# A decoder in six stages on one core: one block with semaphore waits at the stage changes, where all engines met before

## The chip, the cores and the metric

The kernel runs on one core of one Trainium2 chip. A core has five engines, each with its own stream of instructions: TensorE (PE, matrix products; its weight loads are shown apart as PEld), VectorE (DVE), ScalarE (ACT), GpSimd (POOL) and SyncE (SP, which here issues transfers and handles semaphores). They are tied together by semaphores alone. The metric is device time of the program in microseconds; times within a profile count from the start of its span.

## The reference

The input x has 64 rows of 128 tokens with 128 channels. Six residual updates run one after another: an attention and a cross attention, a quantised feed-forward part, a second attention and cross attention, and a mixture of eight experts.

```python
x = x + _L0_attn_ref(_layernorm(x, axis=-1), L0_attn_w_q, L0_attn_w_k, L0_attn_w_v, L0_attn_w_o)
x = x + _L0_xattn_ref(_layernorm(x, axis=-1), ctx_1024, ctx_1024, fside_BxSxS2_0, mask_BxSxS2_ik1, ...)
x = x + _L0_ffn_ref(_layernorm(x, axis=-1), L0_ffn_gate_w, L0_ffn_up_w, L0_ffn_down_w, ...)
x = x + _L1_attn_ref(_layernorm(x, axis=-1), L1_attn_Wk, L1_attn_bk, ...)
x = x + _L1_xattn_ref(_layernorm(x, axis=-1), ctx_1024, L1_xattn_qkv_w, ...)
x = x + _L1_ffn_ref(_layernorm(x, axis=-1), L1_ffn_router_w, L1_ffn_router_b, L1_ffn_w_c_fc, ...)
return x
```

The last update has three weight tensors of 2 MB each: `w_c_fc` and `w_gate` (8 experts x 128 x 512) and `w_c_proj` (8 x 512 x 128), all float32.

## The kernel before

x stays in on-chip memory for the whole program (`core.x`, shown as x_resident). `prepare` loads and folds the weights; then come six functions, one for each update: `l0_attention`, `l0_cross`, `l0_ffn`, `l1_attention`, `l1_cross`, `moe`. In the traces their tiles begin with a_, x_, f_, a_, x_ and m_. A stage works on 16 quads of four batch rows each. Every engine has its own program for the stage, written by hand as a list of segments; `segments` and `wide_segments` write the first segments out, then a loop (`Fori`) over twelve, then the last ones, so that several quads are under way at once. A stage's last instruction on a quad is DVE's residual addition into x, which raises the stage's semaphore `x_out`.

Each stage is a block of its own (`nc.Block()`): at its end all engines meet. `end_pass` (L74) makes them meet a second time, POOL clears the semaphores of the stage, and they meet again. `start_pass` (L67) then raises each counted semaphore of the next stage by one, shared out over the five engines in turn, and there is a fourth meeting. Only then does any engine enter the next stage. A DVE wait for the last residual rows stands at the end of each of the first five stages.

The stages take their tiles from the same on-chip memory, and the tiles are given back at a stage's end. The tiles `w_fc`, `w_gate` and `w_proj` are the exception: they are made after l0_cross and kept until moe. SP loads them as the first thing in l0_ffn (L1600 to L1603), each raising `core.experts_in` by 16. In this kernel the one wait for that semaphore is TensorE's in moe (L2955).

In l0_ffn the work of one quad passes to and fro: DVE's statistics, POOL's `roots` (f_ve, f_lower, f_rstd, f_shift, L1758 to L1767), ACT's `normalise` (f_xn), DVE's maxima and scales (f_amax to f_inv), POOL's `scale_input` (f_xa), and on to TensorE. Each engine takes its instructions in order.

Of the kernel before, what the change touches and what calls it, by code (L numbers as in the profile page):

```python
# [14 lines left out]
N_EXPERT = 8  # L15
CAPACITY = 38

P = 128
C = 128
QUAD = 4  # L20
# [3 lines left out]
UNIT = STEP // STREAMS  # L24
# [18 lines left out]
class Core:  # L43


    def __init__(self, nc, ctx, n_batch):
        self.nc, self.ctx, self.n_batch = nc, ctx, n_batch
        self.pass_sems, self.counted = [], []

        self.loop_end = (n_batch // PER_ITER - 1) * STEP + 2  # L50
# [16 lines left out]
    def start_pass(self):  # L67

        for k, sem in enumerate(self.counted):
            (self.nc.vector, self.nc.scalar, self.nc.gpsimd, self.nc.tensor, self.nc.sync)[k % 5].sem_inc(sem, 1)  # L70
        self.nc.all_engine_barrier()
        self.counted = []

    def end_pass(self):  # L74

        self.nc.all_engine_barrier()
        self.nc.clear_and_free_semaphores(self.pass_sems)
        self.nc.all_engine_barrier()
        self.pass_sems = []
# [127 lines left out]
def segments(engine, n_quads, segment):  # L207


    fixed = lambda t: Quad(1 + UNIT * t, t % 2)  # L210
    n_loops = (n_quads - 4) // 2
    segment(None, fixed(0), None, fixed(1))
    segment(fixed(0), fixed(1), None, fixed(2))
    with engine.Fori(1, 2 + (n_loops - 1) * 2 * UNIT, 2 * UNIT) as i:
        for t in (1, 2):
            q = [Quad(i + UNIT * (t + d), (t + d) % 2) for d in (-1, 0, 1, 2)]
            segment(q[1], q[2], q[0], q[3])
    done = 1 + 2 * n_loops
    for t in range(done, n_quads + 1):
        q = [fixed(t + d) if t + d < n_quads else None for d in (-1, 0, 1, 2)]  # L220
        segment(q[1], q[2], q[0], q[3])


def wide_segments(engine, n_quads, segment, ahead=3):


    roles = range(-1, ahead + 1)

    def fixed(t):
        segment(*[Quad(1 + UNIT * (t + d), (t + d) % 2) if 0 <= t + d < n_quads else None for d in roles])  # L230

    for t in range(-ahead, 1):
        fixed(t)
    n_loops = (n_quads - 1 - ahead) // 2
    with engine.Fori(1, 2 + (n_loops - 1) * 2 * UNIT, 2 * UNIT) as i:
        for t in (1, 2):
            segment(*[Quad(i + UNIT * (t + d), (t + d) % 2) for d in roles])
    for t in range(1 + 2 * n_loops, n_quads + 1):
        fixed(t)
# [42 lines left out]
def l0_attention(core, psum):  # L282
# [3 lines left out]
    nc = core.nc  # L286
# [11 lines left out]
    with ExitStack() as ctx:  # L298
# [32 lines left out]
        core.start_pass()  # L331
        block = ctx.enter_context(nc.Block())
# [8 lines left out]
        def _(dve):  # L341
            def statistics(q):
                if isinstance(q.at, int) and q.at == 1:
                    dve.wait_ge(core.x_first, 16)
                if isinstance(q.at, int) and q.at == 1 + 2 * UNIT:
                    dve.wait_ge(core.x_in, 16 * (core.n_batch // PER_ITER - 1))
                ln.statistics(dve, q, lambda b: quad_cols(core, q, b))
# [114 lines left out]
            dve.wait_ge(sem["x_out"], 1 + UNIT * N_QUADS)  # L462

        @block.gpsimd
        def _(pool):
            def mask(q, m):
# [36 lines left out]
        def _(act):  # L503
            def tanh(q, m, before):
# [72 lines left out]
        def _(pe):  # L577
            def turn_input(q):
# [158 lines left out]
    core.end_pass()  # L737
# [58 lines left out]
def prepare(core, psum, inp):  # L796
# [301 lines left out]
    core.end_pass()  # L1098


def l0_cross(core, psum, inp):
# [10 lines left out]
    with ExitStack() as ctx:  # L1112
# [28 lines left out]
        core.start_pass()  # L1141
        block = ctx.enter_context(nc.Block())

        @block.sync
        def _(sp):
            rows = lambda name, t: inp[name].rearrange("b s d -> s b d")[:, t * QUAD:(t + 1) * QUAD, :]
# [16 lines left out]
        def _(pe):  # L1163
            def turn_input(q):
# [141 lines left out]
        def _(act):  # L1306
            def context_copy(q, h):
# [97 lines left out]
        def _(pool):  # L1405
            def gates(q, n, before):
# [38 lines left out]
            segments(pool, N_QUADS, segment)  # L1445

        @block.vector
        def _(dve):
            def statistics(q, c):
# [92 lines left out]
            dve.wait_ge(sem["x_out"], 1 + UNIT * N_QUADS)  # L1542
        core.ctx = outer
    core.end_pass()


def l0_ffn(core, psum, inp):
# [12 lines left out]
    with ExitStack() as ctx:  # L1560
# [34 lines left out]
        core.start_pass()  # L1595
        block = ctx.enter_context(nc.Block())

        @block.sync
        def _(sp):
            sp.dma_start(core.w_fc[:], inp["L1_ffn_w_c_fc"].rearrange("e c h -> c e h")).then_inc(core.experts_in, 16)  # L1600
# [5 lines left out]
        def _(pe):  # L1606
            def turn_input(q):
# [82 lines left out]
        def _(act):  # L1690
            def normalise(q, k):
# [66 lines left out]
        def _(pool):  # L1758
            def roots(q):
# [63 lines left out]
            wide_segments(pool, N_QUADS, segment)  # L1823

        @block.vector
        def _(dve):
            def statistics(q):
# [124 lines left out]
            dve.wait_ge(sem["x_out"], 1 + UNIT * N_QUADS)  # L1952
        core.ctx = outer
    core.end_pass()


def l1_attention(core, psum):
# [3 lines left out]
    with ExitStack() as ctx:  # L1961
# [19 lines left out]
        core.start_pass()  # L1981
        block = ctx.enter_context(nc.Block())

        @block.tensor
        def _(pe):
            def turn_input(q):
# [57 lines left out]
        def _(act):  # L2044
            def turned(q, j, dst, ready, used):
# [47 lines left out]
        def _(pool):  # L2093
            def roots(q):
# [36 lines left out]
            wide_segments(pool, N_QUADS, segment)  # L2131

        @block.vector
        def _(dve):
            def statistics(q, h):
# [72 lines left out]
            dve.wait_ge(sem["x_out"], 1 + UNIT * N_QUADS)  # L2208
        core.ctx = outer
    core.end_pass()  # L2210


def l1_cross(core, psum, inp):
# [12 lines left out]
    with ExitStack() as ctx:  # L2226
# [31 lines left out]
        core.start_pass()  # L2258
        block = ctx.enter_context(nc.Block())

        @block.sync
        def _(sp):
            for t in range(N_QUADS):
# [7 lines left out]
        def _(pe):  # L2271
            def turn(q, bank, src, ready, done):
# [221 lines left out]
        def _(act):  # L2494
            def evacuate(q, dst, bank, ready, used, done):
# [126 lines left out]
        def _(pool):  # L2622
            def roots(q, k):
# [67 lines left out]
            segments(pool, N_QUADS, segment)  # L2691

        @block.vector
        def _(dve):
            def statistics(q, k, source):
# [120 lines left out]
            dve.wait_ge(sem["x_out"], 1 + UNIT * N_QUADS)  # L2816
        core.ctx = outer
    core.end_pass()


def moe(core, psum, inp, out):
# [17 lines left out]
    with ExitStack() as ctx:  # L2839
# [36 lines left out]
        core.start_pass()  # L2876
        block = ctx.enter_context(nc.Block())
# [10 lines left out]
        def _(pe):  # L2888
            def turn_input(i, s):
# [125 lines left out]
        def _(act):  # L3015
            def input_copy(i, s):
# [76 lines left out]
        def _(pool):  # L3093
            pool.memset(comb[:, :, SLOTS:], 0.0)
# [6 lines left out]
        def _(dve):  # L3101
            link = lambda ins: chain.link(dve, ins)
# [125 lines left out]
    core.end_pass()  # L3228


def decoder(nc, inp, out, n_batch, const_place):

    with ExitStack() as ctx:
# [8 lines left out]
        l0_attention(core, psum)  # L3242
        l0_cross(core, psum, inp)

        core.w_fc = core.sb("w_fc", [P, N_EXPERT, 4 * P])
        core.w_gate = core.sb("w_gate", [P, N_EXPERT, 4 * P])
        core.w_proj = core.sb("w_proj", [P, N_EXPERT, 4, C])
        l0_ffn(core, psum, inp)
        l1_attention(core, psum)
        l1_cross(core, psum, inp)  # L3250
        moe(core, psum, inp, out)
# [19 lines left out]
```

## Time and profile before

| | us |
|---|---|
| median of 3 runs (2282.25 to 2297.09) | 2290.37 |
| the profiled execution | 2291.06 |
| its span, first to last instruction | 2289.0 |
| PE busy in the span | 1809.8 |
| DVE busy | 1725.6 |
| ACT busy | 1455.0 |
| POOL busy | 1212.8 |

The rows further down come from views of this one execution. A row of the timeline reads: start, busy time, engine, line, operation, output and input tiles, number of instructions, and in brackets how long the engine sat idle before it and what released it. An engine name with a q (SPq, POOLq) is its queue: instructions that only issue transfers or handle semaphores and branches. A row of the table by stretches gives each engine's busy time, the mean granted TensorE clock (1.00 is 2.4 GHz, 0.50 is 1.2 GHz), the mean busy share of the 16 DMA engines and what they moved.

### The profile page before, as it was taken

The page shows a single profiled execution, that of the slowest core. Times are in us where ns is not written, and L with a number is a line of the kernel's source. Part 1 is how long each engine was busy: PE and PEld are TensorE (multiplying, and loading weights), DVE is VectorE, ACT ScalarE, POOL GpSimd, SP SyncE. Part 2 cuts the span into 40 slices and gives each one's busy share as a digit, 9 for nine tenths or more (in the row PEclk, how much of TensorE's full clock was granted, in tenths as well). Part 3 has the DMA queues.
Part 4 walks back from the last instruction along what each step waited for, and adds up shares of the span by engine and source line. Part 5 has one row for each costly group of instructions (what it writes and reads, how often), then busy time and mean ns, then how long its engine had stood idle before and what let it go on. Part 6 is the DMA issues. An engine that isn't in the chain of part 4 may idle for free. (4 is left out here: it accounts for less than half of the span.)

```text
span 2289.0 us, 51098 instructions
## 1 busy us (share of the span) xinstructions
PE 1809.8 (79%) x16165; PEld 1325.4 (58%) x16174; DVE 1725.6 (75%) x4051; ACT 1455.0 (64%) x2603; POOL 1212.8 (53%) x1170
## 2 busy tenths in 40 slices
PE   2777777699999953454478689999958999999998
PEld 2555555366666641222245467777745777777776
DVE  4899997488898859999868568888846665666653
ACT  1788888477777744555445368777725666666665
POOL 2556566388888866888767458888840000000000
PEclk7799999699999985555589789999979999999999
DMA  5000000111101021000000000000000000000000
GB/s 144 1 1 0 0 0 2 31 24 25 30 22 29 19 78 34 0 0 0 1 1 0 12 7 9 8 6 6 1 1 1 10 9 9 0 9 9 9 9 10
DMA packets 63115, 32.46 MB, mean 14 GB/s; under 512 B 27736, under 2 KB 59568, under 8 KB 63024
## 3 DMA queue, kind: packets, MB, share of 16 engines
q1 hardware_dynamic: 60576, 30.42, 5.0%
q10 hardware_dynamic: 2448, 0.90, 0.2%
q8 instruction: 47, 0.77, 0.1%
q14 instruction: 44, 0.36, 0.1%
HBM read 27.12 MB, written 4.19 MB: 14 GB/s over the span
## 5 line engine op out<-in xcount | busy, mean ns | idle before, releaser
L3189 DVE SCALAR_TENSOR_TENSOR m_z<-psum,bias_col,m_hb 128x304 f32<-128x304 f32 x256 | 135.1, 532 | 145.1 <-ACT m_hb L3034 136.8
L182 POOL TENSOR_SCALAR mln_ve<-mln_mv 128x4 f32<-128x4 f32 x16 | 3.8, 238 | 432.2 <-DVE mln_mv L160 432.2
L3034 ACT ACTIVATE m_hb<-psum,bias_col 128x304 f32<-128x304 f32 x256 | 131.3, 513 | 140.3 <-PE psum L2930 137.7
L2933 PE MATMUL psum<-m_xt,w_gate 128*128 128x304 f32 x512 | 174.3, 422 | 7.6 <-DVE m_z L3189 7.2
L1412 POOL TENSOR_TENSOR x_gated<-x_score,x_gate 128x1232 f32<-128x1232 f32 x64 | 168.6, 2635 | 12.5 <-ACT x_score L1347 9.5
L2930 PE MATMUL psum<-m_xt,w_fc 128*128 128x304 f32 x512 | 174.2, 422 | 0.6 <-ACT m_xt L3026 0.6
L2942 PE MATMUL psum<-m_hid,w_proj 128*128 128x304 f32 x512 | 170.2, 419 | 0.0
L470 POOL TENSOR_SCALAR_AFFINE_SELECT a_prob<-a_prob 128x1024 f32<-128x1024 f32 x128 | 137.8, 1100 | 51.2 <-ACT a_prob L515 50.5
L1354 ACT COPY x_pT<-psum 77x512 f32<-77x512 f32 x256 | 136.0, 582 | 44.7 <-PE psum L1225 43.2
L1419 POOL TENSOR_TENSOR x_gated<-x_gated,x_rden 128x1232 f32<-128x1232 f32 x64 | 143.9, 2249 | 35.7 <-DVE x_rden L1498 30.6
L509 ACT ACTIVATE a_prob<-psum 128x1024 f32<-128x1024 f32 x128 | 129.7, 1031 | 51.0 <-PE psum L619 30.4
L1225 PE MATMUL psum<-const,x_gated 128*77 128x128 f32 x1024 | 138.3, 279 | 5.1 <-POOL x_gated L1419 2.9
L1225 PEld LDWEIGHTS psum<-const,x_gated 128*77 128x77 f32 x1024 | 115.9, 149 | 40.0 <-issue 21.0
L515 ACT ACTIVATE a_prob<-a_prob 128x1024 f32<-128x1024 f32 x128 | 134.7, 1070 | 0.1
L2933 PEld LDWEIGHTS psum<-m_xt,w_gate 128*128 128x128 f32 x512 | 96.0, 190 | 46.6 <-DVE m_z L3189 14.8
L3041 ACT ACTIVATE m_hid<-m_z 128x304 f32<-128x304 f32 x256 | 114.8, 449 | 9.3 <-DVE m_z L3189 8.8
L2942 PEld LDWEIGHTS psum<-m_hid,w_proj 128*128 128x128 f32 x512 | 96.7, 190 | 32.6
L1620 PE MATMUL psum<-wq,f_xqT 128*128 128x512 bf16 x64 | 38.0, 593 | 93.5 <-DVE f_h L1848 65.8
L1480 DVE TENSOR_REDUCE x_mx<-psum 128x16 f32<-128x1232 f32 x64 | 91.7, 1433 | 22.1 <-PE psum L1213 21.5
L1492 DVE TENSOR_REDUCE x_den<-x_score 128x16 f32<-128x1232 f32 x64 | 91.3, 1427 | 15.9 <-ACT x_score L1347 15.9
L2930 PEld LDWEIGHTS psum<-m_xt,w_fc 128*128 128x128 f32 x512 | 90.1, 190 | 22.6 <-ACT m_xt L3026 1.0
L1486 DVE TENSOR_TENSOR x_score<-psum,x_mx 128x1232 f32<-128x1232 f32 x64 | 92.1, 1438 | 5.0 <-DVE x_mx L1480 1.1
(405 smaller groups left out, 5525.2 us busy)
## 6 DMA issues: line engine op xcount, KB each, us to landing
x_ctx<-in_ctx_dram SPq DMA_DIRECT2D x32, 154.0 KB
x_mask<-in_mask_BxSxS_ik_dram SPq DMA_DIRECT2D x64, 77.0 KB, 2.6
x_resident<-in_x_dram SPq DMA_DIRECT2D x8, 512.0 KB, 7.5
out_dram<-x_resident SPq DMA_DIRECT2D x8, 512.0 KB, 3.2
x_gate<-in_fside_BxSxS_dram SPq DMA_DIRECT2D x16, 154.0 KB, 2.5
w_fc<-in_L_ffn_w_c_fc_dram SPq DMA_DIRECT2D x1, 2048.0 KB, 9.1
w_gate<-in_L_ffn_w_gate_dram SPq DMA_DIRECT2D x1, 2048.0 KB, 14.2
const<-in_const_dram SPq DMA_DIRECT2D x1, 607.0 KB, 6.1
```

Of the source, the lines that this page charges most:

```text
L470: pool.affine_select(out=v, in_=v, compare_op=ALU.is_ge, fill=0.0, base=0, pattern=[[0, 8], [1, P]], channel_multiplier=-1).then_inc(sem[" ...
L509: act.activation(prob[:, m % RING, :], psum[:, b0:b0 + 2, :].rearrange("p g t -> p (g t)"), ACT.Tanh, scale=S_SCALE).then_inc(sem["tanh"], UH)
L515: act.activation(v, v, ACT.Exp, scale=CAP).then_inc(sem["p"], UH)
L1225: ins = pe.transpose(psum[0:NCTX, TURN + j % 2, g * P:(g + 1) * P], gated[:, n % 2, at:at + NCTX], core.ident)
L1354: act.copy(pT[0:NCTX, n % 2, j, :], psum[0:NCTX, TURN + j % 2, :]).then_inc(sem["pT"], 1)
L1412: pool.tensor_tensor(heads(gated[:, n % 2, :]), heads(score[:, n, :]), bc(gate[q.s][:, n, :], 1, H), ALU.mult).then_inc(sem["gated"], UB)
L1419: pool.tensor_tensor(g, g, bc(rden[:, n % 2, :], 2, NCTX), ALU.mult).then_inc(sem["weighted"], UB)
L2930: pe.matmul(psum[:, 2 + k % 2, 0:N * K], core.w_fc[:, e, f * P:(f + 1) * P], rhs, start=True, stop=True).then_inc(sem["h_ps"], PER_STEP)
L2933: pe.matmul(psum[:, 4 + k % 2, 0:N * K], core.w_gate[:, e, f * P:(f + 1) * P], rhs, start=True, stop=True).then_inc(sem["g_ps"], PER_STEP)
L2942: ins = pe.matmul(psum[:, 6 + e % 2, 0:N * K], core.w_proj[:, e, f, :], hid[:, k % 4, :], start=(f == 0), stop=(f == NF - 1))
L3034: act.activation(hb[:, k % 2, :], psum[:, 2 + k % 2, 0:N * K], ACT.Identity, bias=bias[:, fcb + k:fcb + k + 1]).then_inc(sem["h"], PER_STEP)
L3189: dve.scalar_tensor_tensor(out=z[:, k % 2, :], in0=psum[:, 4 + k % 2, 0:N * K], scalar=bias[:, gb + k:gb + k + 1], in1=hb[:, k % 2, :], op ...
```

## The change

All six stages now stand in one block, so that the meeting at each block's end is gone, and with it the three meetings in `end_pass` and `start_pass`. An engine enters a stage by two waits: for `ready`, which SP raises after it has made all the starting increments of the stage's semaphores, and for the full count (257) of the `x_out` of the stage before. The semaphores of a stage are cleared during the next stage: POOL does it after its loop (`clear_old`) and raises `cleared`, for which SP waits before it makes the increments of the stage after. In l0_ffn POOL gets one more wait, for the three expert loads. `meet_and_clear`, with the meetings, is left after `prepare` and at the very end.

```diff
-    def start_pass(self):
-        for k, sem in enumerate(self.counted):
-            (self.nc.vector, self.nc.scalar, self.nc.gpsimd, self.nc.tensor, self.nc.sync)[k % 5].sem_inc(sem, 1)
+    def start_pass(self, block):
+        counted, self.counted = self.counted, []
+        @block.sync
+        def _(sp):
+            if self.n_cleared:
+                sp.wait_ge(self.cleared, self.n_cleared)
+            for sem in counted:
+                sp.sem_inc(sem, 1)
+            sp.sem_inc(self.ready, 1)
+        self.n_ready += 1
+
+    def end_pass(self, x_out):
+        self.old_sems, self.pass_sems, self.x_before = self.pass_sems, [], x_out
+
+    def clear_old(self, pool, x_out):
+        pool.wait_ge(x_out, 1 + UNIT)
+        self.nc.clear_and_free_semaphores(self.old_sems)
+        pool.sem_inc(self.cleared, 1)
+        self.n_cleared, self.old_sems = self.n_cleared + 1, []
+
+    def meet_and_clear(self):
         self.nc.all_engine_barrier()
-        self.counted = []
-
-    def end_pass(self):
-
+        self.nc.clear_and_free_semaphores(self.old_sems + self.pass_sems)
         self.nc.all_engine_barrier()
-        self.nc.clear_and_free_semaphores(self.pass_sems)
-        self.nc.all_engine_barrier()
-        self.pass_sems = []
+        self.old_sems, self.pass_sems = [], []
...
-        core.start_pass()
-        block = ctx.enter_context(nc.Block())
+        x_before = core.x_before
+        core.start_pass(block)
+        ready = core.n_ready
...
         @block.tensor
         def _(pe):
+            pe.wait_ge(core.ready, ready)
+            pe.wait_ge(x_before, core.x_all)
...
-            wide_segments(pool, N_QUADS, segment)
+            pool.wait_ge(core.experts_in, 3 * 16)
+            wide_segments(pool, N_QUADS, segment, after_loop=lambda engine: core.clear_old(engine, sem["x_out"]))
...
-            dve.wait_ge(sem["x_out"], 1 + UNIT * N_QUADS)
         core.ctx = outer
-    core.end_pass()
+    core.end_pass(sem["x_out"])
...
+        with nc.Block() as block:
+            l0_attention(core, psum, block)
+            l0_cross(core, psum, inp, block)
...
+            moe(core, psum, inp, out, block)
+        core.meet_and_clear()
```

The two entry waits are the same in every stage and on every engine, but for l0_attention (only `ready`), SP (only `x_out`) and SP in moe (neither). The change moves instructions at the stage changes alone. On DVE, at the end of l0_attention, the rows before are these; a semaphore's number that is used again goes by its first name, and a0_x_out is l0_attention's residual count.

```order
L408 TENSOR_TENSOR x_resident<-x_resident,psum 128x512 [waits a0_o_ps]
L298 UNCONDITIONAL_BRANCH [waits a0_x_out]
L1447 UNCONDITIONAL_BRANCH [waits barrier_Pool_Activation_PE_DVE_SP_release]
L1453 BN_STATS x_stats<-x_resident 128x6 x4
L1456 MEMSET x_spare 128x1 [waits a0_o_ps]
L1458 BN_AGGR x_mv<-x_stats 128x2 x4
```

And in the changed kernel:

```order
L434 TENSOR_TENSOR x_resident<-x_resident,psum 128x512 [waits a0_o_ps]
L1483 UNCONDITIONAL_BRANCH
L1491 BN_STATS x_stats<-x_resident 128x6 [waits a0_x_out,ready]
L1491 BN_STATS x_stats<-x_resident 128x6 x3
L1494 MEMSET x_spare 128x1 [waits x0_stats]
L1496 BN_AGGR x_mv<-x_stats 128x2 x4
```

One of two branches and the meetings between them are gone; the wait for the residual rows stands at the first statistics.

On POOL, at the change from l0_cross (x_gated) to l0_ffn (f_ and after), the rows before are these; L77 is the clearing, and su_w_in is the number that l0_ffn uses for the finished statistics.

```order
L1419 TENSOR_TENSOR x_gated<-x_gated,x_rden 128x1232 [waits su_rowT,su_wq_ready]
L1112 UNCONDITIONAL_BRANCH
L77 ISA [waits barrier_Pool_Activation_PE_DVE_SP_gather]
L1757 UNCONDITIONAL_BRANCH [waits barrier_Pool_Activation_PE_DVE_SP_gather]
L1761 TENSOR_SCALAR f_ve<-f_mv 128x4 [waits su_w_in]
L1762 TENSOR_SCALAR f_lower<-f_mv 128x4
L1765 TENSOR_TENSOR f_rstd<-f_ve,minus_half 128x4 [waits su_small_in,su_consts]
L1767 TENSOR_TENSOR f_shift<-f_lower,f_rstd 128x4 [waits su_raw_in]
L1773 TENSOR_TENSOR f_xa<-f_xn,f_inv 128x512 [waits su_T_copied,su_max_bc,su_consts]
```

And in the changed kernel:

```order
L1455 TENSOR_TENSOR x_gated<-x_gated,x_rden 128x1232 [waits x0_rden,x0_gated]
L1800 UNCONDITIONAL_BRANCH
L1806 TENSOR_SCALAR f_ve<-f_mv 128x4 [waits experts_in,x0_x_out,su_w_in,ready]
L1807 TENSOR_SCALAR f_lower<-f_mv 128x4
L1810 TENSOR_TENSOR f_rstd<-f_ve,minus_half 128x4 [waits su_small_in,su_consts]
L1812 TENSOR_TENSOR f_shift<-f_lower,f_rstd 128x4 [waits su_raw_in]
L1818 TENSOR_TENSOR f_xa<-f_xn,f_inv 128x512 [waits su_T_copied,su_max_bc,su_consts]
```

The clearing is gone from here, and the first f_ve waits for the expert loads as well.

The clearing now stands later on POOL, at the end of l0_ffn's loop (L258 is the loop's branch, L91 the clearing):

```order
L1827 TENSOR_TENSOR f_xq<-f_xqn,f_sc 128x512 [waits su_scaled,su_ident16]
L258 REGISTER_ALU
L258 COMPARE_AND_BRANCH
L91 ISA [waits f0_x_out]
L1843 TENSOR_TENSOR f_hq<-f_hqn,f_sc 128x1024 [waits a0_chain,a0ln_mv_done]
```

It has come in right behind the loop's branch, ahead of the last four segments.

## Rows read from the trace of the kernel before

**Rows 1.** The timeline at the start and the five stage changes.

```profile
38.78 0.87 DVE L258 BATCH_NORM_STATS2 a0ln_stats<-x_resident 128x6 f32<-128x128 f32 x4 [4.30 <-PEq L71]
...
421.59 0.69 DVE L408 TENSOR_TENSOR x_resident<-x_resident,psum 128x512 f32<-128x512 f32 x1 [3.63 <-PE psum L656]
...
425.00 0.87 DVE L1453 BATCH_NORM_STATS2 x_stats<-x_resident 128x6 f32<-128x128 f32 x4 [2.73 <-PEq L71]
...
840.85 0.69 DVE L1503 TENSOR_TENSOR x_resident<-x_resident,psum 128x512 f32<-128x512 f32 x1 [11.57 <-PE psum L1249]
...
844.69 0.29 DVE L1948 COPY psum<-b_s_down 128x128 f32<-128x128 f32 x1 [3.15 <-PEq L71]
...
1150.84 0.75 DVE L1913 SCALAR_TENSOR_TENSOR x_resident<-psum,alpha,x_resident 128x512 f32<-128x512 f32 x1 [6.77 <-PE psum L1633]
...
1154.39 0.87 DVE L2140 BATCH_NORM_STATS2 a_stats<-x_resident 128x6 f32<-128x128 f32 x4 [2.80 <-PEq L71]
...
1295.98 0.69 DVE L2185 TENSOR_TENSOR x_resident<-x_resident,psum 128x512 f32<-128x512 f32 x1 [2.99 <-issue]
...
1300.64 1.34 DVE L2807 MEMSET x_v<- 128x1536 f32 x1 [3.98 <-PEq L71]
...
1700.74 0.69 DVE L2775 TENSOR_TENSOR x_resident<-x_resident,x_w 128x512 f32<-128x512 f32 x1 [1.49 <-issue]
...
1704.52 0.87 DVE L155 BATCH_NORM_STATS2 mln_stats<-x_resident 128x6 f32<-128x128 f32 x4 [3.09 <-PEq L71]
```

**Rows 2.** Lines 77 (whole span) and 70 (1296 to 1304, SP): durations, first and last start.

```profile
L77 POOLq EVENT_SEMAPHORE_RANGE_CLEAR  x7: 178/244/391, 36.7 to 2288.5; - x7
...
L70 SPq EVENT_SEMAPHORE  x12: 17/17/17, 1298.1 to 1299.1; - x12
```

**Rows 3.** Busy times by stretch: the stage l0_ffn (PE, PEld, DVE, ACT, POOL, clock, DMA).

```profile
844.70:1151.60 306.90, 135.09 (x695) 71.82 (x704) 275.97 (x546) 151.98 (x257) 225.75 (x208) 0.51 0.06 21
```

**Rows 4.** The timeline at the start of l0_ffn.

```profile
844.65 0.37 SPq L1600 DMA_DIRECT2D w_fc<-in_L_ffn_w_c_fc_dram  x1
...
845.87 4.56 SPq L1602 DMA_DIRECT2D w_proj<-in_L_ffn_w_c_proj_dram  x1
...
846.57 0.23 POOL L1761 TENSOR_SCALAR f_ve<-f_mv 128x4 f32<-128x4 f32 x1 [12.27 <-DVE f_mv L1834]
...
848.25 0.20 POOL L1767 TENSOR_TENSOR f_shift<-f_lower,f_rstd 128x4 f32<-128x4 f32 x1
848.49 1.65 ACT L1697 ACTIVATE f_xn<-x_resident,f_shift,f_rstd 128x128 f32<-128x128 f32 x4 [9.09 <-POOL f_shift L1767]
```

**Rows 5.** Transfers by line: the third expert load, from issue to landing in us.

```profile
w_proj<-in_L_ffn_w_c_proj_dram SPq DMA_DIRECT2D x1, 0.5 KB, 20.4
```

**Rows 6.** Busy times by stretch of 5 us (columns as in rows 3).

```profile
845.00:850.00 5.00, 0.00 (x0) 0.00 (x0) 1.32 (x10) 1.51 (x4) 1.67 (x4) 0.50 0.71 240
850.00:855.00 5.00, 0.00 (x0) 0.00 (x0) 3.81 (x19) 0.41 (x2) 1.29 (x2) 0.50 1.03 376
855.00:860.00 5.00, 0.61 (x4) 0.34 (x4) 2.84 (x7) 2.36 (x6) 3.10 (x5) 0.50 1.06 359
860.00:865.00 5.00, 2.25 (x4) 0.52 (x5) 3.43 (x17) 3.36 (x5) 2.73 (x5) 0.50 1.01 277
865.00:870.00 5.00, 2.37 (x8) 0.66 (x7) 4.90 (x8) 3.31 (x7) 1.67 (x2) 0.50 0.03 8
```

**Rows 7.** Line 70 on SP, 36 to 40: its starting increments for l0_attention.

```profile
L70 SPq EVENT_SEMAPHORE  x6: 17/17/17, 37.5 to 37.8; - x6
```

**Rows 8.** Line 235 on POOL, 1152 to 1297: the loop's branches in l1_attention.

```profile
L235 POOLq COMPARE_BRANCH  x6: 40/45/54, 1189.1 to 1267.6; - x6
```

**Rows 9.** Busy times by stretch around the entry of l0_cross (columns as in rows 3).

```profile
415.00:420.00 5.00, 2.70 (x27) 1.80 (x28) 1.44 (x5) 0.59 (x1) 0.45 (x1) 0.92 0.00 0
420.00:425.00 5.00, 1.48 (x7) 1.18 (x6) 0.69 (x1) 0.00 (x0) 0.00 (x0) 0.50 0.00 0
425.00:450.00 25.00, 14.44 (x58) 7.04 (x58) 11.75 (x34) 8.60 (x18) 7.97 (x14) 0.50 0.31 71
```

## Prediction: what bounds the kernel, and what the change does to it

> **What bounds the kernel now.** I read the granted time by stage first, then the timeline at each change of stage, then the queue instructions inside those changes, and last the start of the stage l0_ffn, because the change touches that start in a second way. The reader is to see that a change of stage is a short hole in which no engine computes, and that holes are all the change can take away.
>
> The six stages run strictly one after another. Between the last residual addition of a stage and the first instruction of the next, the vector engine (DVE) stands still: 421.59 + 0.69 = 422.28 to 425.00 is 2.72 us into l0_cross, 841.54 to 844.69 is 3.15 into l0_ffn, 1151.59 to 1154.39 is 2.80 into l1_attention, 1296.67 to 1300.64 is 3.97 into l1_cross, 1701.43 to 1704.52 is 3.09 into moe [rows 1]. That is 15.7 us of a span of 2289.0, or 0.7%. It bounds what the removed meetings can give. Inside a hole stand four meetings of all engines, one clearing of semaphores on POOL (0.18 to 0.39 us, [rows 2]) and the starting increments of the next stage's semaphores. They are shared out over five engines, and where there are many they cost most: SP's own 12 take from 1298.1 to 1299.1 [rows 2], in the longest of the holes.
>
> The stage l0_ffn is bound by DVE: 275.97 us busy of 306.90, and the granted TensorE clock there is 0.51, its lower level of 1.2 GHz nearly all through [rows 3]. Its first quad is a serial chain: DVE's statistics, POOL's four small instructions from 846.57 to 848.45, ACT's normalising from 848.49, then DVE again [rows 4]. While this goes on, three expert weights are loaded. SP issues the first at 844.65 and the last at 845.87; the last lands 20.4 us later, at 866.27 [rows 4, 5]. The DMA engines stay full until about 865 (share 1.03, 1.06, 1.01, then 0.03), and 240, 376, 359 and 277 GB/s over 5 us each make 6.26 MB, the three loads together [rows 6]. In the kernel before nothing of l0_ffn waits for them; the only wait is TensorE's in moe, which begins at 1704.52 [rows 1].
>
> **The change part by part.** First, the meetings go. The engines still enter a stage only when all residual rows are written, so nothing of a stage begins before the old one's last addition; only the hole shrinks. What is left in it is one semaphore wait. The nearest row is a hand-over between engines: POOL's shift ends at 848.45 and ACT begins at 848.49 [rows 4], so 0.04 us; with a branch before it I take 0.1 us. Four of the holes then give 2.72 + 2.80 + 3.97 + 3.09 - 0.4 = 12.2 us. The bounds are 12.6 (nothing left) and 11.4 (0.3 us left each time, three times what I take).
>
> Second, POOL gets a new wait in l0_ffn: `pool.wait_ge(core.experts_in, 3 * 16)` ahead of its first instruction. The order of instructions shows it on the first f_ve row of POOL. Behind it on POOL stands all that POOL does in the stage, and f_shift, which ACT's first instruction needs; DVE, in order, stands behind that ACT result after its first statistics, and TensorE behind them. So the first quad can't pass until the loads have landed. SP issues the first load at 841.54 + 0.1 = 841.64, 3.0 us earlier than 844.65, as its own wait is for the same residual rows. If the loads keep their length they have landed at 866.27 - 3.0 = 863.3. POOL began at 846.57 [rows 4], and now begins at 863.3: l0_ffn moves back by 16.7 us, where its hole alone would have given 3.05. Since the stage is bound by an engine that is busy 90% of it [rows 3] and the delay comes before the first quad, I see no place where it could be made up. Bounds: not below 3.0 us of gain (the wait costs nothing), and 16.3 to 16.7 if the loads end at 865.9 or 866.3. I take 16.7, since the trace times this very transfer.
>
> The Trainium skill, page "DMA: Bandwidth & Descriptors", section on the anatomy of one DMA, gives a fit of about 2.0 us plus the bytes over 436 GB/s, for the other issuing path. By this page an estimate for 6.29 MB is 16.4 us, not the 21.6 from first issue to last landing that the trace has; POOL's delay would be about 11.5 us and the sum below about +1.2. The trace disagrees (277 GB/s in the last 5 us), so its own duration is used.
>
> Third, the starting increments all move to SP. For the first stage they lie on the path: 32 of them, counted from the names in `sems`, where five engines made 6 or 7 each. SP's six took 37.5 to 37.8, 0.06 each [rows 7]; its twelve took 0.09 each [rows 2]. So 32 end at 39.4 to 40.4, where DVE began at 38.78 [rows 1]: 0.6 to 1.6 us lost, and I take 1.2. For the later stages SP does them while the stage before still runs. It first waits for POOL's clearing, which stands behind POOL's loop. The tightest case is l1_attention, whose loop on POOL ends at 1267.6 [rows 8], 29 us before the stage ends; l1_cross has 62 increments, 62 x 0.09 = 5.6 us. So they are covered with 23 us to spare; without that cover they cost up to 5.6 there.
>
> Fourth, the clearing on POOL is now amid work, four times 0.18 to 0.39 us [rows 2]. Other engines wait for POOL only at times; from 0 to 1.6 us, I take 0.5. The final clearing takes two sets of semaphores instead of one: 0.2. No matmul, no transfer and no arithmetic is added or taken away.
>
> Sum: -12.2 + 16.7 + 1.2 + 0.5 + 0.2 = +6.4 us. The profiled execution itself took 2291.06 us, 2.1 more than its span, so 2297.5 by its measure. It stands 0.7 above the median of the runs shown, 2290.37, from which the sum gives 2296.8. I forecast 2297 us, 0.3% slower, which a measurement of this kernel, good to about 1%, can't tell from no change.
>
> **The rivals.** One, the expert wait is hidden, or is satisfied early. Then l0_ffn gains its 3.05 us too: -12.2 - 3.05 + 1.9 = -13.4, or 2277 us. For it: POOL is not the busiest engine in the stage (225.75 us of 306.90, [rows 3]). Against it: 6.26 MB must land, and POOL's first result is needed 2 us after it begins. 0.10.
>
> Two, slower: the increments are not covered. If POOL's clearing came only with its last work of a stage, SP would make 43, 32, 62 and 38 increments (l0_ffn to moe) after it, on the path. At 0.09 each that is 15.8 us, and with four clearings of 0.4 it is 17.4; added to the sum it gives 2314 us. It decides from the point where POOL reaches the clearing less than the increments' own length (2.9 to 5.6 us) before the last addition. Against it stand the 29 us [rows 8] and the order, in which the clearing follows right behind the loop's branch. 0.06.
>
> Three, a shorter hole keeps TensorE's clock up. Over 425 to 450 it is at 0.50 while TensorE is busy 14.44 us [rows 9]; at 2.4 GHz the half of that, 7 us, could go at most. If as much went at a second entry, that would be 2297 - 14 = 2283 us. Against it: the clock falls already in the slice 415 to 420 (0.92), ahead of the hole, with TensorE busy 2.70 of 5 us, and stands at 0.50 from 420 on [rows 9]. 0.06. The Trainium skill, page "TensorE: Matmul & The Clock Gate", part on the clock gate, has the idle engine fall to 1.2 GHz and return with activity; by that rule a shorter hole may help. This trace agrees on the fall, but puts it before the hole.
>
> **How the numbers follow.** My forecast has 0.74, rival one 0.10, two 0.06, three 0.06; 0.04 is left for what I don't see. The likeliest case alone spans 2290 to 2304: its terms' bounds make about -1.5 and +1.5, and the kernel's own runs lie between 2282.25 and 2297.09, some 7 us either side of their median. The range 2282 to 2306 keeps that case and rival three, and leaves out rivals one and two. Faster by over 1% (below 2267.5) none of the cases reaches: 0.03. Slower by over 1% (above 2313.3) only rival two does: 0.06. Within 1%: 0.91.
>
> **What would show it.** Right: DVE's first instruction of l0_cross, l1_attention, l1_cross and moe within 0.3 us of the last residual addition; in l0_ffn, POOL's first f_ve only when the third load has landed, about 21.6 us after the first was issued, with DVE idle some 20 us longer ahead of its first maxima (16.7 + 3.0); the length of each other stage within 2 us of before; DVE's first statistics of all about 1 us later. Wrong: f_ve soon after the statistics while the DMA engines are still full; holes of 2 us or more that are left, or end with a wait for `ready`; a stage entry with the clock at 1.00.

## The result, and the profile after

The changed kernel takes 2298.12 us, the median of 22 runs from 2293.17 to 2307.45, where the kernel before takes 2290.93 beside it (22 runs, 2282.25 to 2298.61). The ratio is 1.0032, with a 95% interval of 1.0020 to 1.0043: a little slower, by 4.6 to 9.9 us. The forecast was 2297. The profiled execution has a span of 2294.8 us, against 2289.0.

The timeline of the changed kernel at the start and at the five stage changes answers to [rows 1]. The columns are the start, the duration, the engine, the line and the operation; in brackets stands the idle time ahead and what ended it.

```profile
39.45 0.87 DVE L283 BATCH_NORM_STATS2 a0ln_stats<-x_resident 128x6 f32<-128x128 f32 x4 [4.88 <-SPq L80]
...
421.00 0.69 DVE L434 TENSOR_TENSOR x_resident<-x_resident,psum 128x512 f32<-128x512 f32 x1 [2.71 <-PE psum L684]
421.79 0.87 DVE L1491 BATCH_NORM_STATS2 x_stats<-x_resident 128x6 f32<-128x128 f32 x4
...
837.63 0.69 DVE L1541 TENSOR_TENSOR x_resident<-x_resident,psum 128x512 f32<-128x512 f32 x1 [11.58 <-PE psum L1281]
...
838.42 0.29 DVE L1996 COPY psum<-b_s_down 128x128 f32<-128x128 f32 x1
...
1165.54 0.75 DVE L1961 SCALAR_TENSOR_TENSOR x_resident<-psum,alpha,x_resident 128x512 f32<-128x512 f32 x1 [6.76 <-PE psum L1674]
1166.39 0.87 DVE L2196 BATCH_NORM_STATS2 a_stats<-x_resident 128x6 f32<-128x128 f32 x4
...
1306.44 0.69 DVE L2241 TENSOR_TENSOR x_resident<-x_resident,psum 128x512 f32<-128x512 f32 x1 [2.07 <-issue]
1307.59 1.34 DVE L2872 MEMSET x_v<- 128x1536 f32 x1 [0.46 <-DVE x_resident L2241]
...
1708.95 0.69 DVE L2840 TENSOR_TENSOR x_resident<-x_resident,x_w 128x512 f32<-128x512 f32 x1 [1.48 <-issue]
1709.75 0.87 DVE L176 BATCH_NORM_STATS2 mln_stats<-x_resident 128x6 f32<-128x128 f32 x4
```

The holes are gone. Into l0_cross, 421.00 + 0.69 = 421.69 to 421.79 leaves 0.10 us of 2.72; l0_ffn has 0.10 of 3.15, l1_attention 0.10 of 2.80, l1_cross 0.46 of 3.97, moe 0.11 of 3.09. Four entries show no waiting time in brackets at all. So the change does what its words say, and yet the kernel is not faster.

The time goes back at the start of l0_ffn. The timeline of the changed kernel there answers to [rows 4].

```profile
838.35 0.37 SPq L1639 DMA_DIRECT2D w_fc<-in_L_ffn_w_c_fc_dram  x1
...
839.56 4.46 SPq L1641 DMA_DIRECT2D w_proj<-in_L_ffn_w_c_proj_dram  x1
...
860.55 0.23 POOL L1806 TENSOR_SCALAR f_ve<-f_mv 128x4 f32<-128x4 f32 x1 [29.47 <-DMA w_proj<-in_L_ffn_w_c_proj_dram]
...
862.59 1.65 ACT L1740 ACTIVATE f_xn<-x_resident,f_shift,f_rstd 128x128 f32<-128x128 f32 x4 [26.40 <-POOL f_shift L1812]
864.35 0.69 DVE L1887 TENSOR_REDUCE f_amax<-f_xn 128x32 f32<-128x512 f32 x1 [24.21 <-ACT f_xn L1740]
```

Read the brackets from top to bottom: POOL waits for the transfer of w_proj, ACT waits for POOL, DVE waits for ACT. That is one wait seen on three engines. Its price isn't the 29.5 us in POOL's bracket, because POOL had nothing to do for some of that time. It is the delay of f_ve, counted from the end of the last residual addition: 841.54 to 846.57 is 5.03 us before, 838.32 to 860.55 is 22.23 after. The tile view of the changed kernel has the third load's time from issue to landing, which answers to [rows 5]:

```profile
DMA to landing us min/median/max: 20.7/20.7/20.7
```

839.56 + 20.7 = 860.26, and f_ve begins 0.3 us later. The busy times by stretch (PE, PEld, DVE, ACT, POOL, clock, DMA share, GB/s) answer to [rows 3] in the first line and to [rows 6] in the others.

```profile
838.40:1166.30 327.90, 134.62 (x695) 71.46 (x704) 276.13 (x546) 151.84 (x257) 225.41 (x208) 0.51 0.06 19
840.00:845.00 5.00, 0.00 (x0) 0.00 (x0) 0.13 (x3) 0.00 (x0) 0.00 (x0) 0.50 0.94 336
845.00:850.00 5.00, 0.00 (x0) 0.00 (x0) 0.00 (x0) 0.00 (x0) 0.00 (x0) 0.50 1.02 361
850.00:855.00 5.00, 0.00 (x0) 0.00 (x0) 0.00 (x0) 0.00 (x0) 0.00 (x0) 0.50 1.06 337
855.00:860.00 5.00, 0.00 (x0) 0.00 (x0) 0.00 (x0) 0.00 (x0) 0.00 (x0) 0.50 0.78 215
```

The stage has the same work as before (DVE 276.13 us, 275.97 in [rows 3]) in a stretch 21.0 us longer, and for 15 us in a row no engine computes at all. Even so the transfer is no faster than before, when DVE, ACT and POOL worked beside it [rows 6].

Stage by stage, the difference of the two spans is made up like this (measured: profiled execution after minus before).

| part | forecast | measured |
|---|---|---|
| start, to DVE's first statistics | +1.2 | +0.7 |
| four holes (into l0_cross, l1_attention, l1_cross, moe) | -12.2 | -11.8 |
| l0_ffn with its hole | +16.7 | +17.9 |
| clearing amid work, and at the end | +0.7 | not apart |
| work of l0_attention, l0_cross, l1_attention, l1_cross, moe with the end | 0 | -1.3, 0.0, -1.5, +1.3, +0.6 |
| sum | +6.4 | +5.8 (parts rounded) |

### The profile page after: what moved, and what is told of

Its sections match the earlier page's. It is cut to its first block and busy times, and to the rows that moved or that the text cites. A ratio compares the mean times of both kernels' runs of the same rounds, so it can differ in the third digit from the quotient of the medians.

```text
span 2294.8 us, 50892 instructions
## 1 busy us (share of the span) xinstructions
PE 1810.2 (79%) x16165; PEld 1326.9 (58%) x16174; DVE 1723.9 (75%) x4051; ACT 1453.6 (63%) x2603; POOL 1211.0 (53%) x1170
```

## The experiments

The theory: the wait for the expert loads costs what the holes give, and more; the increments of the later stages are covered. The rivals: the longer l0_ffn comes of the new way to enter a stage and not of that wait; the increments are free wherever they stand; the holes were long for the meetings and nothing else.

**The wait moved to the end of the loop (wait_late).** POOL waits for the loads only when its loop is done, ahead of the clearing.

```diff
-            pool.wait_ge(core.experts_in, 3 * 16)
-            wide_segments(pool, N_QUADS, segment, after_loop=lambda engine: core.clear_old(engine, sem["x_out"]))
+            def late(engine):
+                engine.wait_ge(core.experts_in, 3 * 16)
+                core.clear_old(engine, sem["x_out"])
+            wide_segments(pool, N_QUADS, segment, after_loop=late)
```

> The changed kernel with one edit: POOL's wait for the three expert loads in l0_ffn stands behind its loop, just ahead of the clearing, and no longer ahead of its first instruction. My theory (the wait at the head holds the whole first quad until the loads have landed, and all else of the change gains): f_ve begins about 2 us after l0_cross's last residual addition and no longer 22.2; l0_ffn, from that addition to its own last, lasts 307 us (before: 310.05, changed: 327.96); the whole 2277 to 2279 us, about 0.6% faster than before and 20 us faster than the changed kernel. Rival (the loss comes from the one block itself, such as late increments or clearings amid POOL's work, and only happens to fall into l0_ffn): l0_ffn stays above 320 us and the whole at 2290 or more.

Measured: 2273.7 us (median of 6), 0.9932 of the kernel before (0.9911 to 0.9952), some 3 us below what was expected. Four runs lie between 2271.31 and 2275.29 and two near 2284; the profiled execution is one of the two, 2284.15 us. The timeline of this kernel at the start of l0_ffn, with the stage's last addition:

```profile
843.52 0.69 DVE L1541 TENSOR_TENSOR x_resident<-x_resident,psum 128x512 f32<-128x512 f32 x1 [15.85 <-PE psum L1281]
...
845.45 4.74 SPq L1641 DMA_DIRECT2D w_proj<-in_L_ffn_w_c_proj_dram  x1
...
846.21 0.23 POOL L1806 TENSOR_SCALAR f_ve<-f_mv 128x4 f32<-128x4 f32 x1 [13.53 <-DVE f_mv L1885]
...
1151.19 0.75 DVE L1964 SCALAR_TENSOR_TENSOR x_resident<-psum,alpha,x_resident 128x512 f32<-128x512 f32 x1 [6.77 <-PE psum L1674]
```

and its busy times over the stage:

```profile
844.90:1152.60 307.70, 139.94 (x704) 71.77 (x704) 276.07 (x547) 152.57 (x258) 225.72 (x208) 0.51 0.06 21
```

f_ve starts 2.00 us after the last addition, while SP is still issuing w_proj. From last addition to last addition the stage takes 307.73 us instead of 327.97, so the wait's full price is 20.2 us; 3.05 of that the vanished hole pays for. The stage is as long as expected (307). The engines enter it here in the same new way, so the first rival falls.

**The wait alone, in the kernel before (before_wait).**

```diff
+            pool.wait_ge(core.experts_in, 3 * 16)
             wide_segments(pool, N_QUADS, segment)
```

> The kernel before with one line added: POOL waits for the three expert loads ahead of its first instruction in l0_ffn; meetings and blocks stay. My theory: f_ve begins when the third load has landed, 21.6 us after the first was issued, so some 19.7 us later than the statistics allow; l0_ffn 327 us and the whole 2307 to 2309. Rival (POOL is busy three quarters of the stage and catches up): l0_ffn within 3 us of 310, the whole 2291 to 2294.

Measured: 2309.79 us (median of 4), ratio 1.008 (1.006 to 1.010). The timeline of this kernel:

```profile
841.66 0.69 DVE L1503 TENSOR_TENSOR x_resident<-x_resident,psum 128x512 f32<-128x512 f32 x1 [16.03 <-PE psum L1249]
...
845.40 0.37 SPq L1600 DMA_DIRECT2D w_fc<-in_L_ffn_w_c_fc_dram  x1
...
867.74 0.23 POOL L1761 TENSOR_SCALAR f_ve<-f_mv 128x4 f32<-128x4 f32 x1 [37.09 <-DMA w_proj<-in_L_ffn_w_c_proj_dram]
...
1171.95 0.75 DVE L1914 SCALAR_TENSOR_TENSOR x_resident<-psum,alpha,x_resident 128x512 f32<-128x512 f32 x1 [6.77 <-PE psum L1633]
```

f_ve stands 22.3 us after the first issue, and from last addition to last addition (842.35 to 1172.70) l0_ffn takes 330.35 us where it took 310.05: +20.3 with all meetings in place. That is 3 us more than the 327 expected, and the whole lies just above the 2307 to 2309 expected; the rival, that POOL catches up, is far off. The same line, added or taken away, has the same price in both structures.

**A wait for one load of three (one_load).** The first load raises a semaphore of its own, and POOL waits for that alone; TensorE waits for both in moe.

```diff
-            sp.dma_start(core.w_fc[:], inp["L1_ffn_w_c_fc"].rearrange("e c h -> c e h")).then_inc(core.experts_in, 16)
+            sp.dma_start(core.w_fc[:], inp["L1_ffn_w_c_fc"].rearrange("e c h -> c e h")).then_inc(core.fc_in, 16)
...
-            pool.wait_ge(core.experts_in, 3 * 16)
+            pool.wait_ge(core.fc_in, 16)
...
-                pe.wait_ge(core.experts_in, 3 * 16)
+                pe.wait_ge(core.fc_in, 16)
+                pe.wait_ge(core.experts_in, 2 * 16)
```

> The changed kernel, but the first expert load (w_fc) raises a semaphore of its own, and POOL's wait at the head of l0_ffn is for that load alone; TensorE in moe waits for all three as before. My theory (the price is the time to the awaited landing, and follows it one for one): f_ve 9.7 us after the last residual addition of l0_cross instead of 22.2, l0_ffn 315.5 us, the whole about 2285.6, some 12.5 us under the changed kernel. Rival (the loss is not the wait but the transfers' being beside POOL's and DVE's work, or a fixed price of a wait for a transfer): l0_ffn 320 us or more, whole at or above 2290.

Measured: 2283.73 us (median of 10), ratio 0.9970 (0.9958 to 0.9982). The timeline of this kernel:

```profile
840.94 0.69 DVE L1541 TENSOR_TENSOR x_resident<-x_resident,psum 128x512 f32<-128x512 f32 x1 [15.90 <-PE psum L1281]
...
851.27 0.23 POOL L1806 TENSOR_SCALAR f_ve<-f_mv 128x4 f32<-128x4 f32 x1 [21.21 <-DMA w_fc<-in_L_ffn_w_c_fc_dram]
...
1156.25 0.75 DVE L1961 SCALAR_TENSOR_TENSOR x_resident<-psum,alpha,x_resident 128x512 f32<-128x512 f32 x1 [6.77 <-PE psum L1674]
```

f_ve now stands 9.64 us after the last addition, and the stage takes 315.37 us, both as expected. Compared with wait_late, f_ve is 7.64 us later and the stage 7.64 us longer. The delay passes into the stage one for one; nothing behind it makes it up.

**A wait for SP instead of for the data (sp_in).** POOL's wait has a purpose other than the data: behind its loop in this same stage POOL clears the semaphore for which SP waited at its entry, and the loads prove that SP is past that wait. SP can say so itself, ahead of the loads.

```diff
             sp.wait_ge(x_before, core.x_all)
+            sp.sem_inc(core.sp_in, 1)
...
-            pool.wait_ge(core.experts_in, 3 * 16)
+            pool.wait_ge(core.sp_in, 1)
```

> The changed kernel, but POOL's wait at the head of l0_ffn is for a semaphore that SP raises right after its own entry wait, ahead of the loads. It gives POOL the same order (SP has passed its wait before POOL clears that semaphore) and no wait for a transfer. My theory: f_ve 2.0 to 2.3 us after the last residual addition, l0_ffn 307 us, the whole 2277 to 2279, the same as with the wait behind the loop. Rival: as there, 2290 or more; or, if a wait at POOL's head itself costs, l0_ffn over 309 us.

Measured: 2278.55 us (median of 6), ratio 0.9952 (0.9935 to 0.9970). The timeline of this kernel:

```profile
837.37 0.69 DVE L1541 TENSOR_TENSOR x_resident<-x_resident,psum 128x512 f32<-128x512 f32 x1 [11.58 <-PE psum L1281]
...
840.06 0.23 POOL L1807 TENSOR_SCALAR f_ve<-f_mv 128x4 f32<-128x4 f32 x1 [9.24 <-DVE f_mv L1883]
...
1145.02 0.75 DVE L1962 SCALAR_TENSOR_TENSOR x_resident<-psum,alpha,x_resident 128x512 f32<-128x512 f32 x1 [6.77 <-PE psum L1675]
```

f_ve stands 2.00 us after the last addition, l0_ffn takes 307.71 us, and the bracket names DVE's statistics, as before the change. This keeps the order that the wait was for, at no cost that shows. Its interval overlaps that of wait_late (0.9911 to 0.9952 against 0.9935 to 0.9970), so which of the two is better stays open; both beat the kernel before and the changed one. Taking POOL's wait out with nothing in its place wasn't tried, since then nothing would order the clearing behind SP's wait.

**The changed kernel again (after_again)**, beside the three that follow, on the same chip as they.

> The changed kernel once more, beside the three below on one chip. Both theories: 1.002 to 1.0045 of the kernel before; in the profile, first instructions of DVE 0.1 us after the last residual addition at four stage changes (0.46 into l1_cross), and f_ve 22.2 us after it in l0_ffn.

Measured: 2295.09 us (median of 12), ratio 1.0019 (1.0005 to 1.0033), slower by 1.1 to 7.6 us than the kernel before beside it. f_ve stands 22.53 us after the last addition, and the holes are 0.10, 0.10, 0.10, 0.45 and 0.10.

**The increments put onto the path (late_inc).** SP makes them only when all residual rows are written.

```diff
                 sp.wait_ge(self.cleared, self.n_cleared)
+            if x_before:
+                sp.wait_ge(x_before, self.x_all)
             for sem in counted:
```

> The changed kernel, but SP waits for the last residual rows of a stage already ahead of the next stage's starting increments, so that these are no longer made while the old stage runs. It shows what the cover is worth. My theory (increments cost SP 0.06 to 0.09 us each and the engines wait for ready): holes of 2.0 to 2.9 us into l0_cross and l1_attention (32 increments each), 3.8 to 5.7 into l1_cross (62), 2.4 to 3.5 into moe (38), f_ve in l0_ffn 2.6 to 3.9 later (43); together 12 to 18 us more than the changed kernel, 2310 to 2316. Rival (an increment costs next to nothing and the price of a hole before was the meetings): holes stay under 1 us, the whole under 2302.

Measured: 2307.73 us (median of 4), ratio 1.0069 (1.0051 to 1.0088), 12.6 above after_again. The timeline of this kernel at the entry of l1_cross:

```profile
1311.34 0.69 DVE L2244 TENSOR_TENSOR x_resident<-x_resident,psum 128x512 f32<-128x512 f32 x1 [2.38 <-PE psum L2075]
...
1316.49 1.34 DVE L2875 MEMSET x_v<- 128x1536 f32 x1 [4.46 <-SPq L83]
```

The bracket names SP's queue, and the hole is 4.46 us, longer than the 3.97 with all meetings. Into l0_cross, l1_attention and moe it is 2.35, 1.92 and 2.28, and in l0_ffn f_ve is 2.4 later than in after_again. Together 2.25 + 1.82 + 4.01 + 2.18 + 2.40 = 12.66 us. That is the low end of what was expected: 1.92, 2.28 and 2.40 lie just below their ranges, and the whole is 2 us below the 2310 expected. The rival that increments are free wherever they stand falls. In the changed kernel itself SP's increments for l1_cross, line 79 from 1200 to 1310, show as

```profile
L79 SPq EVENT_SEMAPHORE  x62: 17/17/17, 1282.4 to 1286.4; - x62
```

that is 62 of them, (1286.4 - 1282.4) / 61 = 0.066 us apart, done 20.7 us before the last addition ends at 1307.13. There they cost nothing.

**Each increment made twice (double_inc, a single run).**

```diff
                 sp.sem_inc(sem, 1)
+                sp.sem_inc(self.spare_sem, 1)
```

> The changed kernel, but SP makes each starting increment twice, the second on a semaphore that nobody waits for. My theory: the first statistics of l0_attention come 1.9 us later (32 more at 0.06), the holes of the later stages stay at 0.1 to 0.5 us, as SP has 29 us and more to spare. Rival (SP is late already and ready is what ends the holes): the hole into l1_cross grows by 3.7 to 5.6 us, and others too.

Measured: 2302.26 us in a single run. DVE's idle time ahead of its first row in this kernel is longer, and no other entry is:

```profile
41.35 0.87 DVE L285 BATCH_NORM_STATS2 a0ln_stats<-x_resident 128x6 f32<-128x128 f32 x4 [7.22 <-SPq L82]
```

The bracket grows from 4.88 (4.88 or 4.89 as well in after_again, wait_late, sp_in and one_load) to 7.22: 2.34 us for 32 more increments, 0.07 each. The starts themselves, 41.35 against 39.45, would give 1.90, as expected, but they don't measure it: sp_in starts at 41.12 without these increments. The later holes stay at 0.10, 0.10, 0.10, 0.45 and 0.11. So the increments are on the path in the first stage alone. The time as a whole rose by more than that, but a single run can't show that apart from the spread (below).

**One meeting less, in the kernel before (one_meeting_less, a single run).**

```diff
     def end_pass(self):
-        self.nc.all_engine_barrier()
         self.nc.clear_and_free_semaphores(self.pass_sems)
```

> The kernel before without the first of the two meetings in end_pass; the meeting at the block's end, which stands right ahead of it, stays. If the meetings are what a hole costs, four of them to a hole of 2.7 us, each hole shrinks by 0.6 to 0.7. If the increments and the clearing make up most of it, by 0.3 or less, the 0.3 us that lie between the two meetings' records in the profile.

Measured: 2288.43 us in a single run. The timeline of this kernel at the entry of l0_cross:

```profile
417.12 0.69 DVE L407 TENSOR_TENSOR x_resident<-x_resident,psum 128x512 f32<-128x512 f32 x1 [2.71 <-PE psum L655]
420.25 0.87 DVE L1452 BATCH_NORM_STATS2 x_stats<-x_resident 128x6 f32<-128x128 f32 x4 [2.43 <-PEq L71]
```

The hole is 2.44 us instead of 2.72, and the others shrink by 0.33, 0.29, 0.32 and 0.23. This meeting is worth some 0.3 us. If the three others of a hole are worth as much (they weren't taken out one by one), four make 1.2 of 2.7 to 4.0 us, and more than half of a hole is increments, clearing, branches and the waits for them. The rival that meetings alone made the holes is unlikely, but only this one meeting was measured.

## Why the prediction was right

**The holes.** Four were to fall to 0.1 us each. Three did, and the fourth kept 0.46, in every kernel with the new entry. The bracket names the last addition itself. It isn't the increments, which end 20.7 us earlier; why the same hand-over takes longer there stays open. The term was -12.2 and measured -11.8.

**The wait for the loads.** The step was that all of POOL's work in the stage stands behind it, with ACT, DVE and TensorE in a row behind POOL, so that the first quad passes only when the third load has landed. The waits of POOL over l0_ffn in the changed kernel (total, times, longest) show it as a single wait, with nothing of its size elsewhere:

```profile
POOL f_ha L1833 <- DVE f_inv L1933: 30.8, 9, 6.7
POOL f_ve L1806 <- DMA w_proj<-in_L_ffn_w_c_proj_dram: 29.5, 1, 29.5
```

The forecast was that f_ve moves back by 16.7 against the entry of the stage; it moved by 22.23 - 5.03 = 17.2. The half us is in two pieces: the transfer took 860.26 - 838.35 = 21.9 us from first issue to last landing, where 21.6 was taken from the kernel before, and from the landing to POOL's start are 0.3 us, for which no term stood. The stage as a whole grew by 17.9. The 0.7 left arises in the first two quads: the second residual addition of the stage starts 80.94 us behind f_ve (at 941.49), where it was 80.25 (926.82), and from there to the stage's last addition nothing is lost (224.05 us against 224.02). It isn't part of the wait, for it stands in wait_late too: 307.73, where 310.05 less the hole's 3.05 would be 307.00. Its cause stays open. That no part of the delay is made up was the step that mattered most, and one_load shows it with a delay of another size.

The transfer's length was rightly taken from the trace. By the fit in the Trainium skill, page "DMA: Bandwidth & Descriptors", section on the anatomy of one DMA, which is given for transfers that GpSimd issues, an estimate was 16.4 us. The changed kernel has 21.9, with 215 GB/s from 855 to 860 while no engine worked, so contention with the engines does not explain the gap.

**The increments.** The term for the first stage was +1.2, with 0.6 to 1.6 as bounds; it measured +0.67 (39.45 against 38.78). The start itself moves by more than that from execution to execution (38.34 in after_again), so DVE's idle time ahead of it is the better measure: 4.88 with the change, 4.30 without it (4.27 in before_wait), so +0.6. The size was off because SP's increments stand 0.06 to 0.07 us apart, here and in double_inc, near the 0.06 of [rows 7] and not the 0.09 of [rows 2], towards which the middle leaned. For the later stages the step "covered" was right: 20 us of cover in l1_cross. The margin was a little smaller than worked out. The queue instructions of POOL at the end of the loop of l1_attention answer to [rows 8]; the second line is the clearing's own wait for POOL's pending work (durations shortest, median and longest in ns, then first and last start):

```profile
L258 POOLq COMPARE_BRANCH  x6: 40/45/45, 1200.3 to 1278.8; - x6
...
L91 POOLq DRAIN  x2: 75/1498/2922, 1278.9 to 1282.1; - x2
L91 POOLq EVENT_SEMAPHORE_RANGE_CLEAR  x2: 87/156/224, 1281.9 to 1282.2; - x2
```

The loop ends 1307.13 - 1278.8 = 28.3 us ahead of the last addition, as forecast (29). But the clearing comes 3.1 us behind it, since a drain of 2.9 us stands ahead of it, which ends just when POOL's last instruction under way does (1281.8 against 1281.7); the prediction had no such step. With 62 increments from 1282.4 to 1286.4 a margin of 20.7 us is left, not 23.

**The clearing amid work** was put at 0.18 to 0.39 us each, from the clearing instruction alone, 0.5 in sum, with 0.2 at the end. With the drain it costs POOL more. POOL's next row in the timeline:

```profile
1282.55 1.27 POOL L2163 TENSOR_TENSOR x_resident<-x_resident,b_l1a_bp 128x512 f32<-128x512 f32 x1 [0.82 <-issue]
```

POOL stands idle for 0.82 us there. In l0_ffn, where the drain is 4.1 us, none of it reaches the path that sets the end: from the last residual addition ahead of the clearing to the stage's last it is 67.53 us (1098.01 to 1165.54), and 67.54 in the kernel before (1083.30 to 1150.84). For the other stages, which differ by up to 1.5 us either way, it wasn't tested, and these terms can't be told from zero.

**The rivals.** One, the wait hidden, fell with POOL's bracket of 29.47. Its price was right, though: 2277 us was worked out for a kernel without the wait's cost, and sp_in and wait_late are such kernels, with 2278.55 and 2273.7. Two, the increments not covered, would have left holes of the size that late_inc shows (1.9 to 4.5), and they are 0.1 to 0.5. late_inc is also a measure of its price. Without the entry of l0_cross, which the rival left out, its delays come to 10.4 us, where 15.8 was put on the increments, at 0.09 each instead of 0.06. Three, a shorter hole keeps the clock up, needed a clock near 1.00 behind the entry of l0_cross. The stretches of the changed kernel there answer to [rows 9]:

```profile
415.00:420.00 5.00, 2.37 (x26) 1.46 (x27) 1.44 (x5) 0.58 (x1) 0.78 (x1) 1.00 0.00 0
420.00:425.00 5.00, 1.57 (x12) 1.25 (x11) 3.37 (x11) 0.00 (x0) 1.51 (x4) 0.76 0.28 63
421.00:446.00 25.00, 13.74 (x58) 7.04 (x58) 11.57 (x35) 8.53 (x17) 7.18 (x14) 0.53 0.31 70
```

By the letter the sign named for it came: the clock (third from the right) is at 1.00 up to the entry, and falls only behind it (0.90 from 421.8 to 422.8, 0.50 in the next us), where before it had fallen ahead of the hole. But TensorE had no work in these 2 us, the mean over the next 25 us is 0.53, and l0_cross took 416.5 us of work in both kernels: nothing was kept.

So the prediction was right for its own reasons: the two large terms, of opposite sign, each came out within 1.2 us of the forecast. That the total came so close, 2298 for 2297, is partly luck, since stages that were put at nothing differ by up to 1.5 us in these two executions and by more in others (last section). And 0.3% could be told from no change, which the prediction denied: the interval leaves out 1.

## What to carry to other kernels

When meetings of all engines are replaced by semaphore waits, look first at the new waits that keep the clearing of semaphores safe. One that stands at the head of an engine's stage can cost nearly the whole of what it waits for, here 20 us of a transfer of 22, against 15 us that the holes gave; let the engine that must be past a point raise a semaphore there, or wait as late as the clearing itself. Work that a sequencer does in a row, here the starting increments, was free ahead of the last result and cost 0.06 to 0.07 us each behind it.

## What the runs showed of the hardware that was not expected

The same stage with the same instructions has no fixed length: it varies with when TensorE's granted clock falls near its end. The changed kernel over the work of l0_cross, over its last 25 us, and over the work of l1_attention:

```profile
421.80:838.30 416.50, 369.34 (x4560) 266.36 (x4560) 347.18 (x449) 293.08 (x512) 339.68 (x193) 0.96 0.11 25
813.30:838.30 25.00, 18.92 (x282) 15.02 (x282) 11.82 (x12) 13.82 (x23) 16.67 (x7) 1.00 0.01 2
...
1166.40:1307.10 140.70, 113.38 (x576) 77.18 (x576) 105.83 (x288) 73.34 (x129) 100.02 (x128) 0.95 0.00 0
```

And wait_late, whose code is the same in these stages, over the same work, with two of the last stretches in l0_cross apart:

```profile
423.20:844.20 421.00, 374.58 (x4560) 270.48 (x4560) 347.36 (x449) 293.73 (x512) 339.93 (x193) 0.94 0.11 25
819.20:844.20 25.00, 19.96 (x210) 15.72 (x210) 7.77 (x10) 10.48 (x17) 13.09 (x6) 0.72 0.01 2
829.20:834.20 5.00, 4.56 (x46) 3.77 (x47) 0.00 (x0) 1.60 (x4) 3.35 (x2) 0.59 0.00 0
834.20:839.20 5.00, 4.33 (x44) 3.53 (x46) 0.00 (x0) 2.28 (x4) 0.00 (x0) 0.50 0.01 3
...
1152.00:1295.00 143.00, 115.59 (x576) 78.73 (x576) 105.88 (x288) 73.41 (x129) 100.13 (x128) 0.92 0.00 0
```

With the clock at 1.00 (2.4 GHz) to the end, l0_cross takes 416.5 us; where it falls to 0.50 (1.2 GHz) some 14 us before the end, 421.0, and 210 matmuls stand in the last 25 us instead of 282. TensorE was busy for 4.56 of 5 us while it fell. Others lie between or beyond: 417.6 us with 0.93 over the last 25 us (after_again), 422.1 with 0.71 (before_wait), but also 417.7 with 1.00 (late_inc), so the last 25 us don't carry all of the spread. In l1_attention it is 140.7 at 0.95 and 143.0 at 0.92. One kernel can have the long l0_cross and another the short one with no edit between them in that stage, and after_again, the same code as the changed kernel, has 142.96 for l1_attention where that has 140.84, from last addition to last addition. Some 7 us together: as much as the change itself moved. What makes the clock fall in one execution and not in another was not found. It does say how two such profiles are to be compared: stage by stage, with the clock beside each, and never by the two spans alone.
